# LSTM in two half-batches: the low float16 part of h is written by GpSimd instead of VectorE

## The edit

In each exact half GpSimd follows its product hf with the subtraction, after a wait for the high part and for its own product. VectorE's function for it is gone, with its two calls. At the end VectorE waits for the last high part, GpSimd for the last low part.

```diff
@@ gpsimd
                         nc.gpsimd.tensor_tensor(hf[:, :, seg], og1[:, :, seg], tc[:, :, seg], ALU.mult).then_inc(X["hf"], 1)
+                        pool.wait_ge(X["h16"], i + 1)
+                        pool.wait_ge(X["hf"], i + 1 - max(cheap - 1, 0))
+                        nc.gpsimd.tensor_tensor(h16[:, 1 - i % 2, :, 1, seg], hf[:, :, seg], h16[:, 1 - i % 2, :, 0, seg],
+                                                ALU.subtract).then_inc(X["h"], 1)
+                for X in S:
+                    pool.wait_ge(X["h"], LEN - first - max(cheap - 1, 0))
@@ vector
-                def lower(i, j, g):
-
-                    if both(i):
-                        u, X, seg = i % 2, S[g], columns(j, g)[0]
-                        dve.wait_ge(X["h16"], i + 1)
-                        dve.wait_ge(X["hf"], i + 1 - max(cheap - 1, 0))
-                        V.tensor_tensor(h16[:, 1 - u, :, 1, seg], hf[:, :, seg], h16[:, 1 - u, :, 0, seg], ALU.subtract).then_inc(X["h"], 1)
@@ vector, the loop over halves
                     if n:
                         high(*halves[n - 1])
                     sums(i, j, g, "g")
-                    if n:
-                        lower(*halves[n - 1])
                     dve.wait_ge(X["if_gate"], i + 1)
@@ vector, the end
                 high(*halves[-1])
-                lower(*halves[-1])
                 for X in S:
-                    dve.wait_ge(X["h"], LEN - first - max(cheap - 1, 0))
+                    dve.wait_ge(X["h16"], LEN - first)
```

## The computation

```python
def step(carry, xw_t):
    prev_h, prev_c = carry
    a = xw_t + prev_h @ Wh
    i = jax.nn.sigmoid(a[:, :Hdim])
    f = jax.nn.sigmoid(a[:, Hdim:2 * Hdim])
    o = jax.nn.sigmoid(a[:, 2 * Hdim:3 * Hdim])
    g = jnp.tanh(a[:, 3 * Hdim:])
    next_c = f * prev_c + i * g
    next_h = o * jnp.tanh(next_c)
    return ((next_h, next_c), next_h)
```

## The kernel as it stood

| | before |
|---|---|
| median of 3 runs | 771.18 us |
| lowest and highest | 759.27, 774.56 us |
| span of the profiled execution | 757.6 us (cores: 751.8 to 757.6) |
| PE (TensorE) busy | 588.9 us, 78% |
| DVE (VectorE) busy | 549.5 us, 73% |
| ACT (ScalarE) busy | 427.2 us, 56% |
| POOL (GpSimd) busy | 270.4 us, 36% |

### Profiler output for the unedited kernel

How to read it: one execution, slowest core, us unless ns; L and a number is a source line. 1 busy time by engine, 2 the same in 40 slices (tenths; PEclk the granted TensorE clock), 3 DMA queues, 4 the chain that set the end, 5 groups by cost and what they waited for, 6 DMA issues and landing times. The chain is left out here.

```text
span 757.6 us, 16736 instructions; the slowest of 8 cores (751.8 to 757.6 us)
## 1 busy us (share of the span) xinstructions
PE 588.9 (78%) x6000; PEld 357.7 (47%) x6000; DVE 549.5 (73%) x1138; ACT 427.2 (56%) x1176; POOL 270.4 (36%) x287
## 2 busy tenths in 40 slices
PE   4968899999958878897766879788774875183998
PEld 2545588998853322332212343224443223162887
DVE  2975678888844569899997879999656394654733
ACT  1477777777743846565863445654536974533431
POOL 0400011111101078886975868885030000000432
PEclk9968879999978989998976999999895797585999
DMA  7420000000001000000000000000399200000000
GB/s 186 130 83 4 3 4 4 4 4 4 4 5 45 0 0 0 1 1 0 1 1 0 0 1 0 1 1 0 51 317 329 85 1 1 1 0 3 1 1 15
DMA packets 12926, 24.53 MB, mean 32 GB/s; under 512 B 3232, under 2 KB 7840, under 8 KB 12832
## 3 DMA queue, kind: packets, MB, share of 16 engines
q1 hardware_dynamic: 12832, 23.34, 10.4%
HBM read 23.07 MB, written 0.26 MB: 31 GB/s over the span
## 5 line engine op out<-in xcount | busy, mean ns | idle before, releaser
L1146 POOL TENSOR_TENSOR hc<-hh,cb 128x512 f32<-128x512 f32 x126 | 164.6, 1322 | 69.7 <-DVE hh L1292 58.4
L941 PE MATMUL ps_y<-hc,ident 128*128 128x512 f32 x256 | 144.4, 661 | 22.7 <-POOL hc L1146 21.1
L1052 ACT ACTIVATE ps_a<-dt,a_neg 128x512 f32<-128x512 f32 x128 | 87.0, 688 | 48.1 <-DVE hh L1292 47.6
L941 PEld LDWEIGHTS ps_y<-hc,ident 128*128 128x128 f32 x256 | 48.1, 206 | 92.5 <-POOL hc L1146 71.1
L1292 DVE TENSOR_TENSOR_SCAN hh<-ps_a,state,bx 128x512 f32<-128x512 f32 x64 | 77.9, 1266 | 3.3 <-ACT ps_a L1052 3.0
L1292 DVE TENSOR_TENSOR_SCAN hh<-ps_a,bx 128x512 f32<-128x512 f32 x64 | 74.8, 1206 | 7.2 <-ACT ps_a L1052 7.0
L474 POOL TENSOR_TENSOR hf<-og,tc 128x62 f32<-128x62 f32 (+2 forms) x66 | 21.0, 319 | 161.6 <-ACT tc L458 116.0
L1258 DVE TENSOR_TENSOR bx<-uu,ps_r 128x1536 f32<-128x1536 f32 x31 | 54.1, 1746 | 17.3 <-ACT b L1044 16.8
L376 PE MATMUL ps_o<-h,wq 128*128 128x32 f16 (+3 forms) x1216 | 48.7, 178 | 0.0
L1044 ACT ACTIVATE b<-ps_r 128x512 f32<-128x512 f32 x31 | 18.5, 597 | 49.6 <-PE ps_r L856 49.6
L409 PE MATMUL ps_if<-h,wq 128*128 128x64 f16 (+1 forms) x1024 | 41.4, 194 | 5.1 <-DVE h L504 0.9
(11 more groups left out here) (441 smaller groups left out, 1416.8 us busy)
## 6 DMA issues: line engine op xcount, KB each, us to landing
g_h<-in_h1T SPq DMA_DIRECT2D x1, 4096.0 KB, 26.3
g_h<-in_h2T SPq DMA_DIRECT2D x1, 4096.0 KB, 36.6
w_f<-in_w_f SPq DMA_DIRECT2D x2, 1024.0 KB, 12.3
w_ada<-in_w_ada SPq DMA_DIRECT2D x1, 1536.0 KB, 8.0
xT<-in_xT SPq DMA_DIRECT2D x2, 512.0 KB, 8.9
wx<-in_Wx SPq DMA_DIRECT2D x2, 512.0 KB, 10.4
wh<-in_Wh SPq DMA_DIRECT2D x1, 1024.0 KB, 11.6
w_in<-in_w_in SPq DMA_DIRECT2D x1, 1024.0 KB, 9.0
```

The source lines that it names most:

```text
L941: nc.tensor.matmul(ps_y[:, c, :], ident[:, :], hc[:, c, :], start=False, stop=n == DS - 1, skip_group_check=True).then_inc(S["y"], 1)
L1052: nc.scalar.activation(ps_a[:, i % 2, :], dt[:, j, c, :], ACT.Exp, scale=a_neg[:, c, n:n + 1]).then_inc(S["ab"], 1)
L1146: nc.gpsimd.tensor_tensor(hc[:, c, :], hh[:, r % 2, c, :], cb[:, r % 3, :], ALU.mult).then_inc(S["hc"], 1)
```

## On the chip

New time over old: 1.0071, so slower.

The changed kernel takes 773.36 us in the median of 20 runs, the kernel before 772.79 us in 20 runs beside it. The ratio, after over before, is 1.0071 with a 95% interval of 1.0035 to 1.0106: slower by 5.5 us (772.79 times 0.0071), with 2.7 to 8.2 us possible. Runs in which a part of the chip was held at a lower clock, which take longer whatever the kernel, are left out of the ratio but not of the medians.

What follows compares the result with a forecast made beforehand. The prediction took the ring of recurrence product, low part, TensorE, reduction and gates to bound the exact steps; 0.03 to 0.15 us more, 33 times, gave about 3 us on 771.18, so 774 us, range 759 to 779 us.

Steps and rivals of the forecast that it cites:

- the 3 us: Whole kernel: 0.03 to 0.15 us more per step of a half-batch, counted 33 times, 1 to 5 us, about 3 us.
- the path product, low part, matmuls, reduction, gates: Exact LSTM steps: this chain, from GpSimd's recurrence product through TensorE, bounds the steps, and the low part is on it.
- the reduction waits for the matmuls: VectorE, exact steps: free 0.15 us after the cell update at 201.40, yet the reduction starts at 201.68, 0.04 us after matmuls.
- the way from the end of the product to the matmuls: Each step of a half-batch: 0.39 us before, 0.42 to 0.54 us after the move, so 0.03 to 0.15 us more.
- The hand-over from the product to the low part: GpSimd after the move: one of two hand-overs on the way to the matmuls, each estimated at 0.05 to 0.11 us.
- the cost counts once per step of a half-batch: Exact steps: the two half-batches overlap, so the added time counts 33 times, though 66 subtractions are moved.
- the high part comes early and costs no wait: Exact steps: the high part, finished at 200.49, is there before GpSimd's product, so the moved subtraction does not wait for it.
- VectorE's freed time brings nothing: VectorE, exact steps: the freed 14.8 us bring nothing, as the product of the gates waits for ScalarE.

## Afterwards

### Why the prediction was right, and which step of it missed

The forecast was a move within the noise of 2%, slightly slower: 774 us, 3 us more than before, in a range of 759 to 779 us. Measured were 773.36 us and a ratio of 1.0071, which is 5.5 us with an interval of 2.7 to 8.2 us. The direction, the range and the change of under 2% hold; the 3 us lie inside the interval. That 773.36 us stand so close to 774 is luck in part: the forecast added 3 us to a median of 3 runs, 771.18 us, which 20 runs put at 772.79 us.

The main cause: the low part of h lies between GpSimd's float32 product and the matmuls of the same half-batch's next step, and this way became 0.11 us longer, from 0.39 to 0.50 us. It had no slack, so an exact step (one in which h is kept in two parts) went from 3.51 to 3.62 us, and the stretch from the first to the last of the 32 exact steps from 112.0 to 115.5 us. With the subtraction moved for only one of the two half-batches the step was 3.62 us as well. With an equal GpSimd operation put beside the path, in the kernel before, the stretch stayed at 111.9 us; with one more operation put into the path of the changed kernel it grew by a further 15.2 us, to 130.7 us.

Point by point:

- That the path product, low part, matmuls, reduction, gates bounds the steps: half right. It had no slack against becoming longer: 0.11 us more in it made the step 0.11 us longer. But the prediction held it for the only bound, and that step failed. With the low part left out altogether and TensorE waiting for the high part only, the exact steps still took 112.0 us, where 104 to 109 us had been expected. A second ring (a closed chain of operations that comes back to its start in the next half), over cell update, tanh, high part, reduction of the sums of gate g, gate g and product of the gates, holds no low part and is as long: 1.76 us per half, 3.52 us per step. So the subtraction could only lose where it was moved to; even one that took no time would have gained nothing.
- That the reduction waits for the matmuls, since VectorE could start 0.15 us after the cell update: right. Without a low part the reduction did start 0.14 us after the cell update. It only brought nothing, as the gate of g, which is computed later, did not move forward with it.
- That the way from the end of the product to the matmuls becomes 0.42 to 0.54 us, from 0.39: right, 0.50 to 0.51 us. The operation takes 0.30 us on GpSimd instead of 0.22 on VectorE. The Trainium skill, "GPSIMD Engine Reference", section 4.1, has GpSimd about twice as slow on elementwise operations with two inputs; for these 64 elements a partition the trace differs, with 304 against 224 ns, 1.36 times, and it is the trace that counts here. The hand-over from the product to the low part, on one and the same engine, was put at 0.05 to 0.11 us and measured 0.14 to 0.15 us, more than the 0.11 us from GpSimd to VectorE before. Keeping a dependent pair on one engine saved no hand-over. The Trainium skill, "GPSIMD Engine Reference", section 2.1, states that consecutive GpSimd instructions are no barrier among the cores it is made of, so that one which reads partitions written by another of these cores needs a wait on the semaphore. Here product and low part cover the same 128 partitions, and no run shows what happens without the wait.
- That the cost counts once per step of a half-batch, since the two overlap: right. With only one of the two half-batches moved, 2.9 of the 3.5 us were there (114.9 us), and the median step was as long as with both, 3.62 us.
- That the high part comes early and costs no wait: only nearly right. The reductions come later now, the high part of the other half-batch stands behind them in VectorE's order, and in one of the two halves looked at it ended at 200.92, beside the product's 200.94. With one more GpSimd operation in the path, that operation waited 0.22 us for the high part.
- That VectorE's freed time brings nothing: right for VectorE, nearly right for the kernel. VectorE's wait for ScalarE's gate grew from 1.5 to 22.7 us between 104 and 208 us. With an equal operation put back in the slot the stretch of exact steps was 116.0 us, 0.5 more, and the median step 3.66 to 3.67 us, 0.04 to 0.05 more: beside that operation GpSimd's subtraction took 349 ns instead of 304, and it is in the path. The prediction put this term at nothing.
- The 3 us: the measured stretch gave 3.5 us, which the interval of 2.7 to 8.2 us covers. The other 2 us of the 5.5 are not pinned to anything. The profiles have 1.4 us of difference behind the exact steps, where both kernels do the same; the kernel without a low part, whose time was that of before (ratio 0.9998), had 2.2 us of it, so differences of this size also appear where the time is the same.

### What to carry to other kernels

In a software pipeline of two halves, look for every ring and add up its length before moving work: here two rings were of the same 3.52 us, so lengthening one cost at full price (0.11 us per step) and removing an operation from it gained nothing (112.0 us with and without the low part). Read the length of a regular step beside the length of the stage: a few odd steps hid 0.6 us of the effect in one kernel here and about 1 us in another. An operation that fills a wait of its engine costs that engine nothing, though it can slow another engine that works beside it (304 to 349 ns here); what counts is the stretch from the end of its input to the start of its reader, hand-overs included, on the engine that gets it. And a busy share that falls (VectorE from 73% to 70%) is no gain where the time comes back as a wait.

### What the runs showed of the hardware

- GpSimd's float32 subtraction of 128x64 into float16 took 304 ns (mean) with VectorE idle for most of it, and 349 ns when VectorE did a subtraction of two SBUF tiles at the same time, both where GpSimd's operation was on the path and where it was spare. As a spare operation in the longer chain, where VectorE was reducing sums from PSUM (TensorE's result memory) instead, it took 306 ns. VectorE's own took 224 ns alone and 224 to 231 ns beside it. The Trainium skill, "GPSIMD Engine Reference", section 8, says that GpSimd shares its SBUF interfaces with VectorE and that instructions of VectorE with two SBUF inputs contend with it; the trace agrees, with nearly all of the delay on GpSimd's side.
- The hand-over within GpSimd, from the end of one operation to the start of the next that waits for it, was not one number: 0.14 to 0.15 us from the product to the low part in the changed kernel, and 0.08 us from the spare operation to the low part in the kernel with the longer chain. Why was not tried.
